# Windowed attention with a gated feed-forward: the mask as 64 more rows of the score contraction

## The chip, the core and the metric

One core of a Trainium2 chip runs the whole program. The metric is the device time of one execution in microseconds (us). TensorE (PE in the profile; its weight loads PEld) multiplies into PSUM banks, VectorE (DVE), ScalarE (ACT) and GpSimd (POOL) work on tiles, and SyncE (SP) issues all DMAs from one queue, in order.

## What is computed

```python
def attn(x, Wq, Wk, Wv, Wo):              # B=8, S=512, D=128, 16 heads of 8, window W=64
    q, k, v = heads(x @ Wq.T), heads(x @ Wk.T), heads(x @ Wv.T)
    key_idx = arange(S)[:, None] + arange(-W + 1, 1)      # the 64 last keys of every query
    valid = (key_idx >= 0) & (key_idx < S)
    scores = einsum("bhsd,bhswd->bhsw", q, k[key_idx]) / 8 ** 0.5
    p = softmax(where(valid, scores, -inf))
    return einsum("bhsw,bhswd->bhsd", p, v[key_idx]) @ Wo.T

def ffn(x):                               # 16 experts, 4 chosen by groups, and a shared one
    c = routed_weights(sigmoid(x @ gate_kernel))
    return einsum("ne,enh->nh", c, expert_ffn(x)) + shared_ffn(x)

xn = layernorm(x)
out = x + attn(xn) * silu(ffn(xn))
```

## The kernel before

There are two stages. **The feed-forward stage** goes through 8 batches of 512 tokens, each in 9 chunks of 128 hidden columns (f = 0 to 8). Between the chunks of one batch the engines do the preparation of the next batch, a piece per chunk (`misc`, `later`): its routing, and its projections Q (f = 2), K (f = 4) and V (f = 7). Each projection is split into three bf16 parts (`qk_part[n]`: the first by ScalarE, the rest by VectorE, the second by ScalarE, the third by GpSimd in `part3`). SyncE writes the parts to DRAM (`q_scr`, `k_scr`, `v_scr`; `parts_out`).

**The attention stage** takes 64 blocks of 64 queries, 8 per batch. A unit is 4 blocks (half a batch). For a unit SyncE loads the parts back (`load_stack`): `k_stack` and `q_stack` hold on 48 partitions the six products of parts that are summed, the other 80 partitions hold zeros (set once by GpSimd). There are two such pairs of tiles, u = 0 and 1, so a unit is refilled while the other is used. A refill is 9 DMAs, 3 for K with runs of 320 columns and 6 for Q of 8 partitions each; after them come 2 for the values (`load_values`).

Every step of TensorE (`step`) is, in this order: `scores` of block k, `values` of block k-3, `shift` of block k-1, one output matmul, a transpose, and `max_transpose` of block k, which waits for VectorE. `scores` fills two PSUM banks: for each, one matmul of 512 columns writes the mask (`mask_t`, `mask_first`, as weights, against the repeated identity `ident_q`), and 8 matmuls of 64 columns add the scores of 8 heads (L1063 and L1065). VectorE's step has `row_max` of both banks (L842), the denominators and sums of block k-3, `minus_max`, `normalise`, and one output piece (`gated` or `residual`, L890). ScalarE has the exponentials, GpSimd their low halves.

What sets the order: each engine's program is written out by hand and runs strictly in order, with semaphores between. On SyncE the refill of u = 0 stands behind a store that waits for the residual of step 3, and the one of u = 1 behind a store that waits for the residual of step 7 (`during`). At the end of the feed-forward stage SyncE waits until all parts are written and the last routing is done, then fills u = 0, its values, u = 1, its values.

Of the kernel before, what the change touches and what calls it, by code (L numbers as in the profile page):

```python
# [17 lines left out]
P = 128  # L18
# [18 lines left out]
PARTS = 3  # L37
# [6 lines left out]
STACK_LOADS = len(PRODUCTS) + len(K_RUNS)  # L44
HBUFS = 3
# [10 lines left out]
def build(nc, x, wq, wk, wv, wo, gate_k, gate_b, w_gate, w_up, w_down, sw_gate, sw_up, sw_down, out):  # L56
# [4 lines left out]
    k_scr = nc.dram_tensor("k_scr", (PARTS, HD, HEADS, BLK + BATCH * SEQ), bf16, kind="Internal").ap()  # L61
# [3 lines left out]
    with ctx:  # L65
# [33 lines left out]
        mask_t = sb("mask_t", [P, 2 * BLK], bf16)  # L99
        mask_first = sb("mask_first", [P, 2 * BLK], bf16)  # L100
        ident_q = sb("ident_q", [P, POS, BLK], bf16)
# [15 lines left out]
        qk_part = [sb(f"qk_part{n}", [P, PARTS, SEQ], bf16) for n in range(2)]  # L117
# [34 lines left out]
        k_stack = [sb(f"k_stack{u}", [P, HEADS, BLK + UNIT], bf16) for u in range(2)]  # L152
# [40 lines left out]
        part3_ok = [sem(f"part3_ok{n}") for n in range(PARTS)]  # L193
        scr_out = [sem(f"scr_out{n}") for n in range(3)]
# [19 lines left out]
        def heads_view(ap):  # L214
            return ap.rearrange("p (t h d) -> p t h d", t=TILES, h=HEADS)

# [15 lines left out]
        def _(sp):  # L232
# [22 lines left out]
            for n in range(PARTS):  # L255
                sp.dma_start(k_scr[n, :, :, 0:BLK].rearrange("d h t -> (d h) t"), zpad[:, 0:BLK]).then_inc(const_in, 16)
# [3 lines left out]
            def parts_out(b):  # L260
                for n, (scr, lead) in enumerate(((q_scr, 0), (k_scr, BLK))):
                    sp.wait_ge(part3_ok[n], b + 1)
                    for part in range(PARTS):
                        sp.dma_start(scr[part, :, :, bass.ds(b * SEQ + lead, SEQ)].rearrange("d h t -> h d t"),
                                     qk_part[n][:, part, :]).then_inc(scr_out[n], 16)
# [3 lines left out]
            with sp.Fori(0, BATCH) as b:  # L269
# [3 lines left out]
            sp.wait_ge(const_in, 16 * (PARTS + 1))  # L273
            sp.wait_ge(const_ok, 5)
            sp.wait_ge(comb_ok, BATCH)


            def load_stack(b, u, used):
                at = b * SEQ + u * UNIT
                if used is not None:  # L280
                    sp.wait_ge(score_ok, used)
                for r, part, count in K_RUNS:
                    sp.dma_start(k_stack[u][r * HD:(r + count) * HD, :, :],  # L283
                                 k_scr[part:part + count, :, :, bass.ds(at, BLK + UNIT)]
                                 .rearrange("n d h t -> (n d) h t")).then_inc(stack_in[u], 16)
                for r, (part, _) in enumerate(PRODUCTS):
                    sp.dma_start(q_stack[u][r * HD:(r + 1) * HD, :, :],  # L287
                                 q_scr[part, :, :, bass.ds(at, UNIT)]).then_inc(stack_in[u], 16)
# [41 lines left out]
        def _(pool):  # L330
# [27 lines left out]
            for u in range(2):  # L358
                then(nc.gpsimd.memset(k_stack[u][:, :, :].rearrange("r h t -> r (h t)").bitcast(f32), 0.0))
# [20 lines left out]
            def window_masks():  # L380
                then(nc.gpsimd.memset(mask_t[:, :], 0.0))
                then(nc.gpsimd.memset(mask_first[:, :], 0.0))
                then(nc.gpsimd.memset(mask_first[0:BLK, 0:BLK], NEG))
                then(nc.gpsimd.memset(ident_q[:, :, :], 0.0))

                for m, cols, base, step in ((mask_t, slice(0, BLK), -1, 1), (mask_t, slice(BLK, None), 0, -1),
                                            (mask_first, slice(BLK, None), 0, -1)):
                    then(nc.gpsimd.affine_select(out=m[0:BLK, cols], in_=m[0:BLK, cols], compare_op=ALU.is_ge, fill=NEG,
                                                 base=base, pattern=[[step, BLK]], channel_multiplier=-step))
                then(nc.gpsimd.affine_select(out=ident_q[:, :, :], in_=ident_q[:, :, :], compare_op=ALU.not_equal, fill=1.0,  # L390
                                             base=0, pattern=[[0, POS], [-1, BLK]], channel_multiplier=1))
                for p in range(2):
                    then(nc.gpsimd.memset(nm[p][:, :], 0.0))

            def pass2_constants(k):

                if k % 2 == 0 and k // 2 < PIECES:
                    rows_of_halves(k // 2)
                if k == 2 * PIECES:
                    window_masks()  # L400
                for u, at in enumerate((10, 12)):
                    if k == at:
                        ready = nc.gpsimd.memset(q_stack[u][:, :, :].rearrange("r h t -> r (h t)").bitcast(f32), 0.0)
                        ready.then_inc(const_ok, 1)

            def part3(n, b):
                pool.wait_ge(part2_ok[n], b + 1)
                if n < 2:
                    nc.gpsimd.tensor_tensor(qk_part[n][:, 2, :], rest[n], qk_part[n][:, 1, :], ALU.subtract).then_inc(part3_ok[n], 1)
# [60 lines left out]
        def _(act):  # L470
# [28 lines left out]
            def part1(n, b, src):  # L499
                act.wait_ge(proj_ok[n], b + 1)  # L500
                wait(act, scr_out[n], 16 * b * (PARTS if n < 2 else 1))
                if n < 2:
                    nc.scalar.activation(qk_part[n][:, 0, :], src[:, :], ACT.Copy,
                                         scale=HD ** -0.5 if n == 0 else 1.0).then_inc(part1_ok[n], 1)
                else:
                    nc.scalar.copy(v_tok[:, :, :, 0:HD], heads_view(src[:, :])).then_inc(part1_ok[n], 1)

            def part2(n, b):
                act.wait_ge(rest_ok[n], b + 1)
                if n < 2:  # L510
                    nc.scalar.copy(qk_part[n][:, 1, :], rest[n]).then_inc(part2_ok[n], 1)
                else:
                    nc.scalar.copy(v_tok[:, :, :, HD:2 * HD], heads_view(rest[2])).then_inc(part2_ok[n], 1)
# [111 lines left out]
        def _(dve):  # L625
# [128 lines left out]

            def part_rest(n, b, src):
                dve.wait_ge(part1_ok[n], b + 1)
                wait(dve, part3_ok[n], b)
                if n == 0:
                    nc.vector.scalar_tensor_tensor(out=rest[n], in0=src[:, :], scalar=HD ** -0.5, in1=qk_part[n][:, 0, :],
                                                   op0=ALU.mult, op1=ALU.subtract).then_inc(rest_ok[n], 1)  # L760
                elif n == 1:
                    nc.vector.tensor_tensor(rest[n], src[:, :], qk_part[n][:, 0, :], ALU.subtract).then_inc(rest_ok[n], 1)
                else:
                    nc.vector.tensor_tensor(heads_view(rest[n]), heads_view(src[:, :]), v_tok[:, :, :, 0:HD], ALU.subtract).then_inc(rest_ok[n], 1)
# [10 lines left out]
            def later(f, b, src=LOOP_BANKS):  # L775
# [12 lines left out]
                if f == 6:  # L788
                    combine(b)
                if f == 8:  # L790
# [137 lines left out]
        def _(pe):  # L928
# [125 lines left out]
            def scores(b, k):  # L1054
# [3 lines left out]
                for h in range(HALVES):  # L1058
# [113 lines left out]
```

## Time and profile before

| | before |
|---|---|
| device time, median of 3 runs | 516.07 us (512.03 to 517.72) |
| the profiled execution | 510.99 us, span 509.3 us |
| mean granted clock of TensorE | 0.943 |
| busy: PE / PEld | 420.7 / 329.2 us (83% / 65%) |
| busy: DVE / ACT / POOL | 428.3 / 300.0 / 315.2 us (84% / 59% / 62%) |
| DMA traffic | 37.00 MB in 61597 packets |

The feed-forward stage ends at about 282 us of the span, and the attention stage takes the rest. Busy time is the share in which an engine executes; what it waits for stands in the views of waits, and the order of events in the timelines. Times are from the span's start.

### The profile page before, as it was taken

Reading aid. Unit: us, or ns where it says so; the run is one execution under the profiler, and the core shown is the slowest. Engines: PE = TensorE matmul, PEld = TensorE weight load, DVE = VectorE, ACT = ScalarE, POOL = GpSimd, SP = SyncE. Lnnn points to the kernel's source line nnn. Section 1 sums busy time; section 2 is a strip of 40 time slices with the busy share of each in tenths; the row PEclk is TensorE's granted clock in tenths of the full one; section 3 lists DMA queues with packets and bytes.
Section 4 is the critical chain, followed back from the end, with each engine's and each line's share of the span. In section 5 each row is a group of like instructions: output and inputs, shape, how many; then the busy total and the mean of one; then the engine's idle time right before and its main releaser. Section 6 shows DMA issues by size and latency. Waiting matters only on the chain.

```text
span 509.3 us, 16156 instructions
## 1 busy us (share of the span) xinstructions
PE 420.7 (83%) x5405; PEld 329.2 (65%) x5468; DVE 428.3 (84%) x1107; ACT 300.0 (59%) x628; POOL 315.2 (62%) x284
## 2 busy tenths in 40 slices
PE   3667886989889987889889887888786979797895
PEld 3555664766758666567557676776675867586773
DVE  5889979978899788997975699989796979788894
ACT  3634463554445545455455687777575868677683
POOL 8678685555554555544455576666575767757573
PEclk9999889889897999989999999999798989999895
DMA  7631101101111011110227366666647475766600
GB/s 179 156 94 31 33 33 32 31 33 42 53 32 32 32 43 51 31 31 34 62 60 115 71 100 115 98 117 92 104 85 114 93 117 87 132 85 117 107 10 22
DMA packets 61597, 37.00 MB, mean 73 GB/s; under 512 B 8384, under 2 KB 61568, under 8 KB 61568
## 3 DMA queue, kind: packets, MB, share of 16 engines
q1 hardware_dynamic: 61568, 36.63, 37.4%
q8 instruction: 15, 0.25, 0.2%
q14 instruction: 14, 0.11, 0.1%
HBM read 24.85 MB, written 11.77 MB: 72 GB/s over the span
## 4 chain that ended last, share of the span: by engine, by line
DVE 34%; PE 19%; issue 14%; SPq 8%; DMA 7%; ACT 2%; DVEq 1%; POOL 0%; POOLq 0%; ACTq 0%
DMA q_stack<-q_scr 7%; DVE mx L842 5%; DVE sil L814 5%; SPq L287 4%; PE bank L933 3%; PE bank L934 3%; PE bank L935 3%; SPq L283 3%; PE bank L1065 2%; PE bank L1079 2%; DVE hid L816 2%; DVE c_rest L751 2%; DVE o_sum L870 1%; DVE c_tok L752 1%; PE bank L1000 1%
## 5 line engine op out<-in xcount | busy, mean ns | idle before, releaser
L428 POOL TENSOR_TENSOR h_lo<-hid,h_hi 128x512 fp32r<-128x512 f32 x72 | 92.9, 1290 | 101.4 <-ACT h_hi L560 98.9
L461 POOL TENSOR_TENSOR work<-hid,work 128x512 f16<-128x512 f32 x64 | 72.8, 1159 | 45.4 <-PE bank L1098 35.2
L842 DVE TRANSPOSE_TENSOR_REDUCE mx<-bank 128x16 f32<-128x512 f32 x128 | 84.6, 697 | 17.8 <-PE bank L1065 15.9
L461 POOL TENSOR_TENSOR work<-sil,work 128x512 f16<-128x512 f32 x64 | 72.8, 1158 | 28.2 <-PE bank L1098 15.3
L1065 PE MATMUL bank<-q_stack,k_stack 128*128 128x64 bf16 x1024 | 53.2, 197 | 22.9 <-DMA q_stack<-q_scr 17.0
L814 DVE TENSOR_TENSOR sil<-sil,bank 128x512 f32<-128x512 f32 x64 | 43.9, 685 | 30.0 <-PE bank L1000 19.5
L1079 PE MATMUL bank<-nm,head_row 128*128 128x32 bf16 x2048 | 61.9, 177 | 7.9 <-DVE nm L859 6.9
L1079 PEld LDWEIGHTS bank<-nm,head_row 128*128 128x128 bf16 x2048 | 55.9, 96 | 11.3 <-DVE nm L859 9.6
L554 ACT ACTIVATE sil<-bank 128x512 f32<-128x512 f32 x72 | 42.9, 595 | 28.8 <-PE bank L935 28.6
L1065 PEld LDWEIGHTS bank<-q_stack,k_stack 128*128 128x128 bf16 x1024 | 47.6, 101 | 17.4 <-issue 3.1
L560 ACT CAST h_hi<-hid 128x512 fp32r<-128x512 f32 x72 | 44.4, 616 | 23.6 <-DVE hid L816 22.1
L594 ACT ACTIVATE hid<-bank 128x512 f32<-128x512 f32 x64 | 34.7, 595 | 35.9 <-PE bank L1079 33.9
L933 PE MATMUL bank<-xt_hi,gate_hi 128*128 128x512 f32 x72 | 33.6, 467 | 19.9 <-DVE hid L816 18.3
L816 DVE TENSOR_TENSOR hid<-sil,bank 128x512 f32<-128x512 f32 x64 | 44.0, 687 | 2.2
L594 ACT ACTIVATE sil<-bank 128x512 f32<-128x512 f32 x64 | 34.7, 595 | 15.0 <-PE bank L1079 14.6
L1097 PE MATMUL bank<-v_win,work 128*128 128x50 bf16 x512 | 36.8, 188 | 2.5 <-POOL work L461 1.8
L933 PE MATMUL bank<-h_hi,dn_hi 128*128 128x512 f32 x72 | 37.0, 514 | 0.5 <-POOL h_lo L428 0.5
L601 ACT CAST work<-hid 128x512 f16<-128x512 f32 x64 | 36.4, 616 | 0.8
L601 ACT CAST work<-sil 128x512 f16<-128x512 f32 x64 | 36.4, 616 | 0.7
L1098 PE MATMUL bank<-v_win,work 128*128 128x50 bf16 x512 | 36.5, 187 | 0.0
L933 PEld LDWEIGHTS bank<-xt_hi,gate_hi 128*128 128x128 f32 x72 | 14.4, 200 | 29.8 <-DVE hid L816 25.6
L1097 PEld LDWEIGHTS bank<-v_win,work 128*128 128x128 f16 x512 | 31.1, 98 | 3.4 <-ACT work L611 2.7
(165 smaller groups left out, 1144.8 us busy)
## 6 DMA issues: line engine op xcount, KB each, us to landing
v_win<-v_scr SPq DMA_DIRECT2D x32, 200.0 KB, 3.7
q_stack<-q_scr SPq DMA_DIRECT2D x96, 64.0 KB
k_stack<-k_scr SPq DMA_DIRECT2D x16, 240.0 KB
v_scr<-v_tok SPq DMA_DIRECT2D x8, 400.0 KB, 2.7
q_scr<-qk_part SPq DMA_DIRECT2D x24, 128.0 KB, 2.5
k_scr<-qk_part SPq DMA_DIRECT2D x24, 128.0 KB, 2.3
k_stack<-k_scr SPq DMA_DIRECT2D x16, 160.0 KB
x_all<-in_L_attn_x SPq DMA_DIRECT2D x8, 256.0 KB, 4.6
```

Source lines behind the costliest of these rows:

```text
L428: nc.gpsimd.tensor_tensor(h_lo[h][:, :], hid[h][:, :], h_hi[h][:, :].bitcast(f32), ALU.subtract).then_inc(hlo_ok, 1)
L461: nc.gpsimd.tensor_tensor(p_lo[k], prob[k][:, :], p_hi[k], ALU.subtract).then_inc(plo_ok, 1)
L560: nc.scalar.copy(h_hi[h][:, :], hid[h][:, :]).then_inc(hhi_ok, 1)
L594: nc.scalar.activation(prob[at][:, :], ps_s[at][:, :], ACT.Exp).then_inc(prob_ok, 1)
L601: nc.scalar.copy(p_hi[at], prob[at][:, :]).then_inc(phi_ok, 1)
L814: nc.vector.tensor_tensor(sil[k % 2][:, :], sil[k % 2][:, :], ps_u[k % 2][:, :], ALU.mult).then_inc(su_ok, 1)
L816: nc.vector.tensor_tensor(h, sil[k % 2][:, :], ps_c[k % 2][:, :], ALU.mult).then_inc(hid_ok, 1)
L842: nc.vector.tensor_reduce(mx[k % 2][:, h * 2 * POS:(h + 1) * 2 * POS], ps_s[(k * HALVES + h) % SBANKS][:, :].rearrange("p (n q) -> p n q", ...
L933: mm(dst, a_hi, b_hi, start=start, stop=False)
L1065: last = mm(dst[:, pos * BLK:(pos + 1) * BLK], k_stack[u][:, head, at:at + 2 * BLK], q_stack[u][:, head, at:at + BLK], start=False, stop=T ...
L1079: last = mm(ps_s[(k * HALVES + h) % SBANKS][:, cols], head_row[:, h * 2 * POS + row, :], nm[k % 2][:, :], start=False, stop=True, skip_gro ...
L1097: mm(dst, p_hi[at][:, cols], v, start=True, stop=False)
```

## The change

The score matmuls contract over 112 rows instead of 128: 48 of products and 64 of mask. The 64 mask rows of `k_stack` hold the mask of a block (row r is query r), those of `q_stack` an identity, so that one matmul per head gives scores and mask together; the mask matmuls are gone, and the first head's matmul starts the bank.

For that each block has its own 128 key columns (64 of the previous block, 64 of its own) in `k_stack`, where neighbouring blocks shared columns before. `k_scr` holds the keys in this doubled form: a new tile `k_win` keeps the three parts of K in the right halves, and a new VectorE copy, `previous_blocks` at f = 7, fills the left halves with the block before. SyncE writes K out after that copy (`pair_ok`).

The mask and identity rows are the same for all batches. GpSimd builds them once (`mask_u`, `ident_q`), and 5 new DMAs (`load_windows`) copy them, repeated for 16 heads, into the four stack tiles ahead of the first fill. TensorE waits for them (`window_in`) before the first scores. GpSimd no longer zeroes the stacks, and the loop of `parts_out` is written out.

```diff
     def parts_out(b):
+        sp.wait_ge(pair_ok, b + 1)
+        for part in range(PARTS):
+            sp.dma_start(k_scr[part, :, :, bass.ds(b * SEQ * 2, SEQ * 2)].rearrange("d h t -> h d t"),
+                         k_win[:, part, :, :].rearrange("p w t -> p (w t)")).then_inc(scr_out[1], 16)
...
+    def load_windows(u):
+        for blk, count, rows in ((0, 1, mask_u[u][:, 0:1, :]), (1, UNIT_BLOCKS - 1, mask_u[u][:, 1:, :])) if u == 0 else \
+                ((0, UNIT_BLOCKS, mask_u[u][:, :, :]),):
+            sp.dma_start(k_stack[u][ROWS:STACK_ROWS, :, blk:blk + count, :].rearrange("r h w t -> r h (w t)"),
+                         rows.rearrange("r w t -> r (w t)").unsqueeze(1).to_broadcast([BLK, HEADS, count * 2 * BLK])).then_inc(window_in, 16)
+        sp.dma_start(q_stack[u][ROWS:STACK_ROWS, :, :],
+                     ident_q[:, :, :].rearrange("r w t -> r (w t)").unsqueeze(1).to_broadcast([BLK, HEADS, UNIT])).then_inc(window_in, 16)
...
     def load_stack(b, u, used):
-            sp.dma_start(k_stack[u][r * HD:(r + count) * HD, :, :],
-                         k_scr[part:part + count, :, :, bass.ds(at, BLK + UNIT)]
+            sp.dma_start(k_stack[u][r * HD:(r + count) * HD, :, :, :].rearrange("r h w t -> r h (w t)"),
+                         k_scr[part:part + count, :, :, bass.ds(2 * at, 2 * UNIT)]
...
+            for u in range(2):
+                load_windows(u)
             for u in range(2):
                 load_stack(0, u, None)
...
-            for u in range(2):
-                then(nc.gpsimd.memset(k_stack[u][:, :, :].rearrange("r h t -> r (h t)").bitcast(f32), 0.0))
...
-                for u, at in enumerate((10, 12)):
-                    if k == at:
-                        ready = nc.gpsimd.memset(q_stack[u][:, :, :].rearrange("r h t -> r (h t)").bitcast(f32), 0.0)
...
+            def previous_blocks(b):
+                dve.wait_ge(part3_ok[1], b + 1)
+                nc.vector.tensor_copy(k_win[:, :, 1:, 0:BLK], k_win[:, :, 0:BLOCKS - 1, BLK:2 * BLK]).then_inc(pair_ok, 1)
...
-                    mask = mask_first if k == 0 else mask_t
-                    mm(dst[:, :], mask[:, :], ident_q[:, :, :].rearrange("r h q -> r (h q)"), start=True, stop=True)
                     for pos, head in enumerate(heads(h)):
-                        last = mm(dst[:, pos * BLK:(pos + 1) * BLK], k_stack[u][:, head, at:at + 2 * BLK],
-                                  q_stack[u][:, head, at:at + BLK], start=False, stop=True, skip_group_check=True)
+                        last = mm(dst[:, pos * BLK:(pos + 1) * BLK], k_stack[u][0:STACK_ROWS, head, k % UNIT_BLOCKS, :],
+                                  q_stack[u][0:STACK_ROWS, head, at:at + BLK], start=(pos == 0), stop=True, skip_group_check=True)
...
                 if k == DOWN_LAG - 1:
                     pe.wait_ge(hid_ok, BATCH * CHUNKS)
+                    pe.wait_ge(window_in, 16 * 5)
                     scores(0, 0)
```

On SyncE's queue, where the feed-forward stage ends, these DMAs stood in a row before (the last part of the values, then the two fills; shapes are partitions x heads x columns):

```order
33 L267 DMA v_scr<-v_tok 128x4x400
34 L269 REGISTER_ALU
35 L269 COMPARE_AND_BRANCH
36 L283 DMA k_stack<-k_scr 24x16x320
37 L283 DMA k_stack<-k_scr 16x16x320
38 L283 DMA k_stack<-k_scr 8x16x320
39 L287 DMA q_stack<-q_scr 8x16x256 x6
40 L295 DMA v_win<-v_scr 128x2x400 x2
```

At the same place of the changed program (the last K and V, then the windows and the first fill) there stands now:

```order
39 L277 DMA k_scr<-k_win 16x8x1024 x3
40 L280 DMA v_scr<-v_tok 128x4x400
41 L294 DMA k_stack<-mask_u 64x16x128
42 L294 DMA k_stack<-mask_u 64x16x384
43 L296 DMA q_stack<-ident_q 64x16x256
44 L294 DMA k_stack<-mask_u 64x16x512
45 L296 DMA q_stack<-ident_q 64x16x256
46 L304 DMA k_stack<-k_scr 24x16x512
47 L304 DMA k_stack<-k_scr 16x16x512
48 L304 DMA k_stack<-k_scr 8x16x512
49 L308 DMA q_stack<-q_scr 8x16x256 x6
```

Five DMAs have come in ahead of the first fill, and the K loads of every fill have rows of 512 columns in place of 320.

On TensorE, at the start of the attention stage (the last `down` of the feed-forward stage is the three matmuls on h_hi and h_lo), the program before has:

```order
750 L1063 MATMUL bank<-ident_q,mask_first 128x512
751 L1065 MATMUL bank<-q_stack,k_stack 128x64 x8
752 L1063 MATMUL bank<-ident_q,mask_first 128x512
753 L1065 MATMUL bank<-q_stack,k_stack 128x64 x8
754 L933 MATMUL bank<-h_hi,dn_hi 128x512
755 L934 MATMUL bank<-h_lo,dn_hi 128x512
756 L935 MATMUL bank<-h_hi,dn_lo 128x512
757 L1072 MATMUL bank<-ident,mx 32x128
```

The changed program has in the same place:

```order
750 L1090 MATMUL bank<-q_stack,k_stack 128x64 x16
751 L960 MATMUL bank<-h_hi,dn_hi 128x512
752 L961 MATMUL bank<-h_lo,dn_hi 128x512
753 L962 MATMUL bank<-h_hi,dn_lo 128x512
754 L1097 MATMUL bank<-ident,mx 32x128
```

The mask matmuls between the score matmuls are gone, here and in all 64 blocks; the rest of TensorE's order is the same.

On VectorE, in the feed-forward stage at f = 7 and 8 of the first loop turn (products of chunk 7, product of chunk 8, then the routing weights for the next batch), the changed program has one new instruction, which was not there before:

```order
101 L841 TENSOR_TENSOR sil<-sil,bank 128x512
102 L843 TENSOR_TENSOR hid<-sil,bank 128x512
103 L778 COPY k_win<-k_win 128x3x7x64
104 L839 TENSOR_TENSOR hid<-sil,bank 128x512
105 L770 CAST c_tok<-comb 128x4x16
106 L771 TENSOR_TENSOR c_rest<-comb,c_tok 128x64
```

The copy stands between the product of chunk 7 and that of chunk 8, once for each batch.

## Rows read from the trace of the kernel before

**Rows 1.** Stages: us, busy PE PEld DVE ACT POOL (instructions), PEclk, DMA share, GB/s

```profile
0.00:20.00 20.00, 10.41 (x39) 8.95 (x40) 13.89 (x54) 10.25 (x18) 16.55 (x21) 1.00 0.93 211
263.00:282.00 19.00, 18.54 (x80) 13.54 (x79) 10.99 (x16) 10.08 (x18) 11.81 (x10) 1.00 0.69 107
310.00:480.00 170.00, 141.71 (x3397) 119.69 (x3448) 147.18 (x447) 124.78 (x297) 111.84 (x100) 0.94 0.65 105
```

**Rows 2.** Who waited for whom, of the whole run: us in total, times, longest

```profile
DVE mx L842 <- PE bank L1065: 15.9, 7, 3.6
PE bank L1065 <- DMA q_stack<-q_scr: 17.0, 6, 4.0
```

**Rows 3.** Timeline of VectorE, steps of the attention stage: start, us, what, idle before

```profile
342.84 1.31 DVE L842 TRANSPOSE_TENSOR_REDUCE mx<-bank 128x16 f32<-128x512 f32 x2
...
345.84 1.31 DVE L842 TRANSPOSE_TENSOR_REDUCE mx<-bank 128x16 f32<-128x512 f32 x2
...
360.88 1.47 DVE L842 TRANSPOSE_TENSOR_REDUCE mx<-bank 128x16 f32<-128x512 f32 x2 [1.99 <-PE bank L1065]
```

**Rows 4.** Timeline of the SyncE queue, one refill of a unit: start, us, issues

```profile
345.77 0.37 SPq L302 DMA_DIRECT2D out_x<-work  x1
346.39 2.37 SPq L283 DMA_DIRECT2D k_stack<-k_scr  x3
348.86 4.77 SPq L287 DMA_DIRECT2D q_stack<-q_scr  x6
```

**Rows 5.** Chain of waits in order of time, end of the same refill

```profile
352.95 6.63 DMA q_stack<-q_scr
359.58 0.53 issue
```

**Rows 6.** Stretches of the first fill and of that refill, columns as rows 1

```profile
265.00:286.40 21.40, 20.69 (x143) 15.01 (x143) 11.98 (x21) 10.92 (x19) 11.01 (x9) 1.00 0.74 122
348.00:349.60 1.60, 1.60 (x57) 1.48 (x56) 1.54 (x7) 1.51 (x5) 0.43 (x2) 1.00 0.86 183
349.60:354.80 5.20, 3.82 (x88) 3.03 (x87) 5.14 (x13) 3.52 (x9) 4.13 (x4) 1.00 0.74 71
```

**Rows 7.** Timeline of TensorE behind the refill

```profile
360.56 0.61 PE L1063 MATMUL bank<-ident_q,mask_first 128*128 128x512 bf16 x1
360.96 0.64 PE L1065 MATMUL bank<-q_stack,k_stack 128*128 128x64 bf16 x8
...
363.74 0.42 PE L1072 MATMUL bank<-ident,mx 128*32 128x128 f32 x1
```

**Rows 8.** Timeline of the SyncE queue, end of the feed-forward stage

```profile
260.49 0.40 SPq L267 DMA_DIRECT2D v_scr<-v_tok  x1
263.35 2.47 SPq L283 DMA_DIRECT2D k_stack<-k_scr  x3
...
271.28 2.89 SPq L283 DMA_DIRECT2D k_stack<-k_scr  x3
```

**Rows 9.** Timeline of TensorE, start of the attention stage

```profile
282.97 0.38 PE L1063 MATMUL bank<-ident_q,mask_first 128*128 128x512 bf16 x1
283.19 0.40 PE L1065 MATMUL bank<-q_stack,k_stack 128*128 128x64 bf16 x8
```

**Rows 10.** Timeline of VectorE and GpSimd around chunk 8 of one batch

```profile
194.87 0.69 DVE L812 TENSOR_TENSOR hid<-sil,bank 128x512 f32<-128x512 f32 x1
195.47 0.19 DVE L750 CAST c_tok<-comb 128x64 bf16<-128x64 f32 x1
195.66 1.29 POOL L428 TENSOR_TENSOR h_lo<-hid,h_hi 128x512 fp32r<-128x512 f32 x1 [1.43 <-ACT h_hi L560]
195.69 1.34 DVE L751 TENSOR_TENSOR c_rest<-comb,c_tok 128x64 f32<-128x64 f32 x1
```

**Rows 11.** Timeline of GpSimd and VectorE at a memset of the old stacks

```profile
84.09 1.80 POOL L403 MEMSET q_stack<- 128x2048 f32 x1
84.78 1.14 DVE L705 TENSOR_SCALAR g_rank<-g_rank 128x16 f32<-128x16 f32 x1
```

More of the change, by code:

```diff
@@ L97, in build @@
         warm = sb("warm", [P, 1], f32)
-        mask_t = sb("mask_t", [P, 2 * BLK], bf16)
-        mask_first = sb("mask_first", [P, 2 * BLK], bf16)
-        ident_q = sb("ident_q", [P, POS, BLK], bf16)
+        mask_u = [sb(f"mask_u{u}", [BLK, UNIT_BLOCKS, 2 * BLK], bf16) for u in range(2)]
+        ident_q = sb("ident_q", [BLK, UNIT_BLOCKS, BLK], bf16)
         head_row = sb("head_row", [P, HALF_ROWS, P], bf16)
@@ L116, in build @@
         xt_lo = [sb(f"xt_lo{p}", [P, SEQ], f32r) for p in range(2)]
-        qk_part = [sb(f"qk_part{n}", [P, PARTS, SEQ], bf16) for n in range(2)]
+        q_part = sb("q_part", [P, PARTS, SEQ], bf16)
+        k_win = sb("k_win", [P, PARTS, BLOCKS, 2 * BLK], bf16)
         work = sb("work", [P, 8 * SEQ], f32)
@@ L151, in build @@
         q_stack = [sb(f"q_stack{u}", [P, HEADS, UNIT], bf16) for u in range(2)]
-        k_stack = [sb(f"k_stack{u}", [P, HEADS, BLK + UNIT], bf16) for u in range(2)]
+        k_stack = [sb(f"k_stack{u}", [P, HEADS, UNIT_BLOCKS, 2 * BLK], bf16) for u in range(2)]
         v_win = [sb(f"v_win{u}", [P, 2, UNIT_BLOCKS // 2, HEADS * VC], bf16) for u in range(2)]
@@ L215, in heads_view, with qk_part, by_block @@
             return ap.rearrange("p (t h d) -> p t h d", t=TILES, h=HEADS)
+        def qk_part(n, part):
+            if n == 0:
+                return q_part[:, part, :].rearrange("p (w t) -> p w t", t=BLK)
+            return k_win[:, part, :, BLK:2 * BLK]
+        def by_block(ap):
+            return ap.rearrange("p (w t) -> p w t", t=BLK)
         def loop(eng, body, n):
@@ L254, in _ @@
             sp.wait_ge(const_ok, 2)
-            for n in range(PARTS):
-                sp.dma_start(k_scr[n, :, :, 0:BLK].rearrange("d h t -> (d h) t"), zpad[:, 0:BLK]).then_inc(const_in, 16)
             sp.dma_start(v_scr[0:BLK, :], zpad[0:BLK, :]).then_inc(const_in, 16)
             def parts_out(b):
[L261 to L265, printed above, removed]
+                sp.wait_ge(part3_ok[0], b + 1)
+                for part in range(PARTS):
+                    sp.dma_start(q_scr[part, :, :, bass.ds(b * SEQ, SEQ)].rearrange("d h t -> h d t"),
+                                 q_part[:, part, :]).then_inc(scr_out[0], 16)
+                sp.wait_ge(pair_ok, b + 1)
+                for part in range(PARTS):
+                    sp.dma_start(k_scr[part, :, :, bass.ds(b * SEQ * 2, SEQ * 2)].rearrange("d h t -> h d t"),
+                                 k_win[:, part, :, :].rearrange("p w t -> p (w t)")).then_inc(scr_out[1], 16)
                 sp.wait_ge(part3_ok[2], b + 1)
@@ L268, in parts_out @@
                              v_tok[:, :, :, :].rearrange("p t h c -> p t (h c)")).then_inc(scr_out[2], 16)
-            with sp.Fori(0, BATCH) as b:
+            for b in range(BATCH):
                 parts_out(b)
@@ L357, in _ @@
             pool.wait_ge(const_ok, 3)
-            for u in range(2):
-                then(nc.gpsimd.memset(k_stack[u][:, :, :].rearrange("r h t -> r (h t)").bitcast(f32), 0.0))
+            then(nc.gpsimd.memset(k_win[:, :, 0, 0:BLK], 0.0))
             def weights_low(n):
@@ L380, in window_masks @@
             def window_masks():
-                then(nc.gpsimd.memset(mask_t[:, :], 0.0))
-                then(nc.gpsimd.memset(mask_first[:, :], 0.0))
-                then(nc.gpsimd.memset(mask_first[0:BLK, 0:BLK], NEG))
+                for u in range(2):
+                    then(nc.gpsimd.memset(mask_u[u][:, :, :], 0.0))
                 then(nc.gpsimd.memset(ident_q[:, :, :], 0.0))
[L386 to L389, printed above, removed]
+                for u in range(2):
+                    for cols, base, step in ((slice(0, BLK), -1, 1), (slice(BLK, None), 0, -1)):
+                        then(nc.gpsimd.affine_select(out=mask_u[u][:, :, cols], in_=mask_u[u][:, :, cols], compare_op=ALU.is_ge, fill=NEG,
+                                                     base=base, pattern=[[0, UNIT_BLOCKS], [step, BLK]], channel_multiplier=-step))
+                then(nc.gpsimd.memset(mask_u[0][:, 0, 0:BLK], NEG))
                 then(nc.gpsimd.affine_select(out=ident_q[:, :, :], in_=ident_q[:, :, :], compare_op=ALU.not_equal, fill=1.0,
-                                             base=0, pattern=[[0, POS], [-1, BLK]], channel_multiplier=1))
+                                             base=0, pattern=[[0, UNIT_BLOCKS], [-1, BLK]], channel_multiplier=1))
                 for p in range(2):
-                    then(nc.gpsimd.memset(nm[p][:, :], 0.0))
+                    last = nc.gpsimd.memset(nm[p][:, :], 0.0)
+                    if p == 0:
+                        then(last)
+                last.then_inc(const_ok, 1)
             def pass2_constants(k):
@@ L510, in part2 @@
                 if n < 2:
-                    nc.scalar.copy(qk_part[n][:, 1, :], rest[n]).then_inc(part2_ok[n], 1)
+                    nc.scalar.copy(qk_part(n, 1), by_block(rest[n])).then_inc(part2_ok[n], 1)
                 else:
@@ L789, in later @@
                     combine(b)
+                if f == 7:
+                    previous_blocks(b)
                 if f == 8:
```

18 lines of the change are left out of this document (10 added, 8 removed).

## Prediction

> **What bounds the kernel now.** First the table of stages. In the attention stage (310 to 480 us) VectorE is busy for 147.18 of 170 us and TensorE for 141.71; the DMA share is 0.65 [rows 1]. Busy shares do not tell which of the two leads, so next comes VectorE's timeline. A step runs from one pair of `row_max` to the next, 342.84 to 345.84, 3.0 us, and neither row has idle time in front of it [rows 3]: VectorE goes from one instruction to the next, and the scores are there before it asks. Only the first block of a batch is different: at 360.88 VectorE has stood idle for 1.99 us. The view of waits says how often: VectorE waits for L1065 15.9 us in 7 times, and TensorE for the refill of `q_stack` 17.0 us in 6 [rows 2].
>
> Then the refill itself. Behind a store, SyncE issues 3 K loads from 346.39 and 6 Q loads from 348.86, 7 us of issuing [rows 4]. The chain shows the last Q load landing 6.63 us after its issue began, at 359.58 [rows 5]: 13.2 us from first issue to landing. While it travels, the transfer is fast in the first 1.6 us (183 GB/s), then 71 GB/s for 5.2 us with the engines at 0.74 [rows 6]. So the transfers are behind the issues, and what is added to them comes out at the landing. The attention stage is VectorE's steps, plus a wait for a refill once per batch.
>
> The seam of the stages: SyncE starts the first fill at 263.35 and that of u = 1 at 271.28 [rows 8], and TensorE does the first scores at 282.7 [rows 9] without a wait for data. If the fill takes 13.2 us as the refill, it lands at 276.6: 6 us of slack.
>
> **The change part by part.**
>
> *Mask matmuls gone.* Each costs 0.22 us at the full clock (282.97 to the next piece at 283.19 [rows 9]), 128 of them 28 us of TensorE. In the steps this is covered by VectorE [rows 3], so nothing; in the first steps of the stage, where VectorE has no denominators yet, up to 4 x 0.22 us can show: -1. Behind a refill TensorE leads: there the spacing is 0.40 us (360.56 to 360.96 [rows 7]), that of the lower clock level (1.2 and not 2.4 GHz), as TensorE had stood still. One mask matmul lies ahead of the first scores and one ahead of the max transposition at 363.74. That is 0.4 us at least and 0.8 at most; I take 0.6 per refill.
>
> *Wider K loads.* 48 rows x 16 heads x 192 more columns x 2 bytes are 0.295 MB more per unit; the number of runs stays. At 183 GB/s this is 1.6 us, at the mean of the first fill (122 GB/s) 2.4 us, at 71 GB/s 4.2 us [rows 6]; if the count of runs sets the time and not their length, nothing. I take 1.9 us, near the fast stretch, since half of the K bytes go in the one DMA that is issued first. Net of the mask matmuls: 1.3 us per refill. One refill per batch is waited for, and six were [rows 2]; with the fill of batch 1, which had little slack, 7: +9. The ends are 7 x (0 - 0.6) = -4 and 7 x (4.2 - 0.4) = +27. What is queued behind the waiting scores on TensorE is the whole step, `values` and `shift` of older blocks too, so ScalarE and GpSimd stop with it. The refill of u = 1 grows as well, but its use moves back by as much.
>
> *Windows.* 64 rows x 16 heads x (128 + 384 + 256 + 512 + 256) columns x 2 bytes = 3.15 MB go ahead of the first K load on the same queue. No transfer from SBUF to SBUF is in the trace. The nearest rows: 211 GB/s when the inputs come in [rows 1] gives 14.9 us, 183 gives 17.2, 122 gives 25.8 [rows 6]. I take 17.2, since the windows use 64 partitions, more than a Q load's 8 and less than the inputs' 128. The fill of u = 0 then lands at 263.35 + 17.2 + 13.2 + 1.9 = 295.7, less 2 us as its issues go out while the windows travel: 293.7, 11 us after 282.7. The fill of u = 1 is needed four steps later and comes another us late: +12. The ends are +8 (211 GB/s, all other slack used) and +20 (122 GB/s). To vanish, the windows would have to pass within the 6 us of slack, 520 GB/s; the fastest row has 211. Behind the new wait TensorE holds back the last `down` too, which is needed only six steps later.
>
> The Trainium skill has a rule against this term: SBUF — State Buffer, in its summary of rules for kernel authors, puts SBUF-to-SBUF transfers at 436 GB/s. By it the windows would take 7.2 us (an estimate from that page) and the sum would be 10 us lower; no run here shows such a transfer yet.
>
> *The copy at f = 7.* 3 x 7 x 64 = 1344 bf16 elements, SBUF to SBUF. The nearest rows: a cast of 64 elements 0.19 us, a product of 512 elements 0.69 us [rows 10], so 0.19 to 1.8 us; I take 0.8. It delays the product of chunk 8 and the routing weights behind it. But there VectorE waits for GpSimd anyway: `c_rest`, 64 elements, takes 1.34 us because GpSimd's `h_lo` starts at 195.66 and holds it up [rows 10]. So I let half of it show: 8 x 0.4 = +3.2, ends 0 and +14. Its own wait, for the third part of K, which GpSimd makes at f = 5, should be over. If it were not, the K and V stores and the first fill, all behind it on SyncE, would be late by as much.
>
> The Trainium skill has a price for it: by VectorE: DVE Perf Modes, the side-by-side for 2048 bf16 elements, a copy of this kind takes 0.69 us, so some 0.5 us for 1344 (an estimate from that page), and the sum would be 1 us lower.
>
> *Memsets gone.* While a `q_stack` memset ran (84.09, 1.80 us), VectorE's `g_rank`, 16 elements, took 1.14 us [rows 11]. Two such: -1.6 (ends 0 and -3). The `k_stack` memsets at the start, the larger masks in the first turn, the longer K stores and the unrolled loop I cost at nothing: GpSimd waits for weights there, and the V store at 260.49 [rows 8] comes after the K store in either kernel. Without that cover each costs an us or so.
>
> **Sum.** -1 + 9 + 12 + 3.2 - 1.6 = +21.6 us. On the profiled execution, 510.99 us (span 509.3 and 1.7 around it), that is 532.6. That execution lies 1% under the median of the runs shown, 516.07; carried over to the median it is 537.7, and I forecast 537.
>
> **Rivals.**
> *A. TensorE leads the steps.* Then the 28 us come off, and 516 + 21.6 - 28 = 510, not slower. It needs VectorE to stand in front of `row_max` in every step; for it speaks that TensorE is busy almost as long [rows 1], against it that VectorE's waits for L1065 are 7 and not 128 [rows 2]. It decides if over 17 us, 0.13 per mask matmul, come off. Chance 0.12, half of it over 1% faster.
> *B. Longer runs cost nothing,* because each run costs its handling: the K term is -4 in place of +9, 524.5 us. For it speaks the slow stretch, 71 GB/s with busy engines [rows 6], against it 183 GB/s just before. 0.12.
> *C. The windows hide:* copied within SBUF, they pass in the slack and the term is 0, 525.5 us. It needs 520 GB/s. 0.08, and with B together (512.5) another 0.05. By the Trainium skill's rule on SBUF-to-SBUF transfers above the windows would cost about a us, the side of C.
> *D. The clock.* TensorE has less to do and stands still longer at each refill. If the lower level, which rows 7 show for two pieces, held for a quarter of the 64 steps: TensorE's 2.5 us per step (141.71/170 x 3.0), less 0.44, would double to 4.1 and lead VectorE's 3.0 by 1.1 us, +18, 555 us. For it speaks 0.94 in this stage [rows 1], against it that most of the stage is at the full level. 0.08.
>
> **How the numbers follow.** The forecast has 0.55. Under 511 us (over 1% faster, about what a measurement of this kernel can tell from no change) lie half of A and some of B with C: 0.08. Within 1%, 511 to 521, lie the rest of these and the low edge of B and C: 0.12. Slower: 0.80. The range 520 to 554 leaves out A, B with C, and half of D, some 0.2. Its low end takes in B or C alone, its high end windows at 122 GB/s with K at 2.4 us.
>
> **What would show it.** In the profile of the changed kernel: (1) TensorE's first scores near 294 us and not 283, with a wait for `window_in` or the first fill; if they are at 283 to 285, C. (2) Batches in the attention stage about 1.3 us longer than before, with VectorE's waits for scores still about 7 and longer, and a landing later than 13.2 us after the first issue; if the landing is as before, B. (3) VectorE's step outside the refills still 3.0 us; if it is 2.6, A. (4) The copy in the row of `previous_blocks`: about 0.8 us; batches of the feed-forward stage longer by 0.4. (5) The granted clock near 0.94; clearly lower is D. The prediction is wrong altogether if the seam does not move and the steps get shorter.

## The result and the profile after

The changed kernel takes 581.01 us (median of 10 runs, 575.04 to 591.58), the kernel before in runs beside it 514.24 us (508.88 to 521.48): ratio 1.126, 95% interval 1.120 to 1.133. Slower was forecast, but 537 us, and 554 at most. Ratios are of the fast runs alone, since some executions of any kernel here take one or two per cent longer, so a ratio can differ a little from that of the medians. The profiled execution took 583.24 us, 72.3 more than the 510.99 of before.

| | before | after |
|---|---|---|
| profiled execution | 510.99 us | 583.24 us |
| first scores of the attention stage | 282.7 us | 306.9 us |
| attention stage, to the end of the span | 226.6 us | 274.6 us |
| mean granted clock of TensorE | 0.943 | 0.841 |
| busy: PE / DVE | 420.7 / 428.3 us | 433.7 / 429.8 us |
| DMA traffic | 37.00 MB in 61597 packets | 47.96 MB in 66366 packets |

So 24.2 us are lost at the seam of the two stages and 48.0 in the attention stage. Busy times hardly moved (TensorE's did not fall with the 128 mask matmuls, at a lower mean clock); the loss is waiting. The view of waits of the changed kernel, as [rows 2] (in total, times, longest):

```profile
PE bank L1090 <- DMA q_stack<-q_scr: 77.6, 15, 19.1
DVE mx L869 <- PE bank L1090: 71.4, 15, 21.8
```

TensorE waited 6 times for a refill before, for 17.0 us in all; now it waits 15 times for 77.6 us, two of them for the first fills, and VectorE waits behind it. The longest is the one at the seam. SyncE's timeline there, as [rows 8], and the first scores on TensorE, as [rows 9]:

```profile
265.12 0.38 SPq L280 DMA_DIRECT2D v_scr<-v_tok  x1
268.55 1.42 SPq L294 DMA_DIRECT2D k_stack<-mask_u  x2
270.02 1.37 SPq L296 DMA_DIRECT2D q_stack<-ident_q  x1
271.43 2.51 SPq L294 DMA_DIRECT2D k_stack<-mask_u  x1
273.99 4.05 SPq L296 DMA_DIRECT2D q_stack<-ident_q  x1
278.07 8.76 SPq L304 DMA_DIRECT2D k_stack<-k_scr  x3
286.88 5.06 SPq L308 DMA_DIRECT2D q_stack<-q_scr  x6
```

```profile
306.89 1.01 PE L1090 MATMUL bank<-q_stack,k_stack 112*128 112x64 bf16 x16 [19.10 <-DMA q_stack<-q_scr]
```

And the table of stages, columns as [rows 1]; the first two lines are the windows travelling, and the first fill behind them:

```profile
270.00:288.00 18.00, 17.34 (x73) 12.34 (x72) 9.27 (x14) 8.96 (x16) 11.03 (x9) 1.00 0.97 185
288.00:306.00 18.00, 0.00 (x0) 0.00 (x0) 0.00 (x0) 0.00 (x0) 0.01 (x1) 0.57 0.89 86
310.00:480.00 170.00, 124.24 (x2852) 106.64 (x2849) 127.41 (x378) 109.17 (x253) 95.88 (x85) 0.79 0.75 106
```

The windows fill the DMA engines (0.97) for 18 us at 185 GB/s. Then for another 18 us nothing computes, while the first fill comes in at 86 GB/s. In the attention stage all engines are less busy than in [rows 1], VectorE 127 us of 170 instead of 147.

Now one refill in the attention stage. SyncE, as [rows 4]:

```profile
371.01 0.37 SPq L323 DMA_DIRECT2D out_x<-work  x1
371.65 2.66 SPq L304 DMA_DIRECT2D k_stack<-k_scr  x3
374.41 5.18 SPq L308 DMA_DIRECT2D q_stack<-q_scr  x6
...
385.62 2.41 SPq L304 DMA_DIRECT2D k_stack<-k_scr  x3
388.13 7.48 SPq L308 DMA_DIRECT2D q_stack<-q_scr  x6
...
402.87 2.37 SPq L304 DMA_DIRECT2D k_stack<-k_scr  x3
```

The end of that refill in the chain, as [rows 5], and the scores behind it and behind the next ones on TensorE:

```profile
378.88 9.80 DMA q_stack<-q_scr
```

```profile
388.80 1.03 PE L1090 MATMUL bank<-q_stack,k_stack 112*128 112x64 bf16 x16 [4.95 <-DMA q_stack<-q_scr]
404.01 1.03 PE L1090 MATMUL bank<-q_stack,k_stack 112*128 112x64 bf16 x16 [3.03 <-DMA q_stack<-q_scr]
...
554.14 1.03 PE L1090 MATMUL bank<-q_stack,k_stack 112*128 112x64 bf16 x16 [6.93 <-DMA q_stack<-q_scr]
```

VectorE's steps in between, as [rows 3]:

```profile
376.36 1.31 DVE L869 TRANSPOSE_TENSOR_REDUCE mx<-bank 128x16 f32<-128x512 f32 x2
...
379.21 1.31 DVE L869 TRANSPOSE_TENSOR_REDUCE mx<-bank 128x16 f32<-128x512 f32 x2
...
382.19 1.31 DVE L869 TRANSPOSE_TENSOR_REDUCE mx<-bank 128x16 f32<-128x512 f32 x2
...
389.44 1.31 DVE L869 TRANSPOSE_TENSOR_REDUCE mx<-bank 128x16 f32<-128x512 f32 x2 [4.42 <-PE bank L1090]
```

Each tile pair goes round a loop: 388.80, scores on the new data; 402.87, four steps later, its next refill begins; then the refill. The four steps mostly take 14.1 us, the refill from first issue to scores 18.6 us (mean of the last 12; 371.65 to 388.80 is 17.2). That makes 32.7 us, and the batches are 33.1 apart (388.80 to 554.14 is ten units of 16.5). The same loop before, first and last of six waits on TensorE:

```profile
333.11 0.40 PE L1065 MATMUL bank<-q_stack,k_stack 128*128 128x64 bf16 x8 [2.38 <-DMA q_stack<-q_scr]
...
470.66 0.40 PE L1065 MATMUL bank<-q_stack,k_stack 128*128 128x64 bf16 x8 [2.42 <-DMA q_stack<-q_scr]
```

Five batches in 137.6 us, 27.5 each: 13.2 of refill from first issue to scores (mean of the six) and the 14.3 that remain for the steps. The steps stayed, the refill grew by 5.4 us. Of the 48 us of the stage, these five batches (371.51 to 534.85 now, from the same timeline) give 25.8, the two ahead of them, where TensorE did not wait before, 14.2, and the last one to the end 8.0.

### The profile page after: what moved, and what is told of

Read it like the earlier page. It is cut to its first block, busy times and chain, and to the rows that moved or that the text cites. A ratio compares the mean times of both kernels' runs of the same rounds, so it can differ in the third digit from the quotient of the medians.

```text
span 581.5 us, 15835 instructions
## 1 busy us (share of the span) xinstructions
PE 433.7 (75%) x5340; PEld 342.9 (59%) x5340; DVE 429.8 (74%) x1115; ACT 300.4 (52%) x628; POOL 308.9 (53%) x282
## 2 busy tenths in 40 slices
DMA packets 66366, 47.96 MB, mean 82 GB/s; under 512 B 9056, under 2 KB 63264, under 8 KB 66336
## 4 chain that ended last, share of the span: by engine, by line
DVE 26%; DMA 17%; PE 16%; SPq 15%; issue 11%; ACT 1%; DVEq 1%; POOL 0%; POOLq 0%; ACTq 0%
DMA q_stack<-q_scr 16%; SPq L308 6%; SPq L304 5%; DVE sil L841 4%; DVE mx L869 3%; PE bank L960 3%; PE bank L961 3%; PE bank L962 3%; PE bank L1090 1%; PE bank L1104 1%; DVE hid L843 1%; DVE o_sum L897 1%; DVE e_rank L749 1%; DVE g_gt L723 1%; PE bank L1027 1%
## 5 line engine op out<-in xcount | busy, mean ns | idle before, releaser
L1090 PE MATMUL bank<-q_stack,k_stack 112*128 112x64 bf16 x1024 | 57.4, 216 | 78.2 <-DMA q_stack<-q_scr 77.6
L1090 PEld LDWEIGHTS bank<-q_stack,k_stack 112*128 112x128 bf16 x1024 | 49.2, 113 | 87.7 <-issue 77.1
L1104 PE MATMUL bank<-nm,head_row 128*128 128x32 bf16 x2048 | 63.4, 181 | 9.2 <-DVE nm L886 8.2
L1104 PEld LDWEIGHTS bank<-nm,head_row 128*128 128x128 bf16 x2048 | 57.7, 99 | 13.0 <-DVE nm L886 11.7
L960 PE MATMUL bank<-xt_hi,gate_hi 128*128 128x512 f32 x72 | 35.1, 487 | 20.9 <-DVE hid L843 19.4
L1122 PE MATMUL bank<-v_win,work 128*128 128x50 bf16 x512 | 43.0, 200 | 4.3 <-POOL work L481 1.3
L1123 PE MATMUL bank<-v_win,work 128*128 128x50 bf16 x512 | 42.3, 199 | 0.0
L1122 PEld LDWEIGHTS bank<-v_win,work 128*128 128x128 f16 x512 | 36.4, 107 | 8.9 <-ACT work L631 2.7
L1123 PEld LDWEIGHTS bank<-v_win,work 128*128 128x128 f16 x512 | 36.6, 107 | 0.0
```

The source lines that it names most:

```text
L960: mm(dst, a_hi, b_hi, start=start, stop=False)
L1090: last = mm(dst[:, pos * BLK:(pos + 1) * BLK], k_stack[u][0:STACK_ROWS, head, k % UNIT_BLOCKS, :], q_stack[u][0:STACK_ROWS, head, at:at + ...
L1104: last = mm(ps_s[(k * HALVES + h) % SBANKS][:, cols], head_row[:, h * 2 * POS + row, :], nm[k % 2][:, :], start=False, stop=True, skip_gro ...
L1122: mm(dst, p_hi[at][:, cols], v, start=True, stop=False)
L1123: last = mm(dst, p_lo[at][:, cols], v, start=False, stop=True)
```

## The experiments

The question is what makes the refill 5.4 us longer, when 1.9 were expected for its bytes. In the expectations theory W (width) says that it is the added bytes, at a rate nearer the slow stretch of [rows 6]; theory P (pitch) says that it is the distance of the rows in DRAM (16384 bytes now). Further rivals are the place of the runs in SBUF, other traffic in the same queue, the mask matmuls and TensorE's clock. Ratios are to the kernel before on the same chip, with 95% intervals.

**The bytes alone.** The kernel before, but every K load takes 512 columns instead of 320; what is computed stays.

```diff
-        k_stack = [sb(f"k_stack{u}", [P, HEADS, BLK + UNIT], bf16) for u in range(2)]
+        k_stack = [sb(f"k_stack{u}", [P, HEADS, 2 * UNIT], bf16) for u in range(2)]
...
-                                 k_scr[part:part + count, :, :, bass.ds(at, BLK + UNIT)]
+                                 k_scr[part:part + count, :, :, bass.ds(at, 2 * UNIT)]
...
```

> The kernel before with K loads of 512 columns per run in place of 320 (the 192 more are not used), rows 9216 bytes apart. Bytes as in the changed kernel, mask matmuls still there. Theory P: the refill grows by 1 to 3 us, 520 to 535 us. Theory W: as in the changed kernel without its seam, 545 to 565 us.

553.18 us, ratio 1.072 (1.062 to 1.082). No windows, no copy, mask matmuls still there. Its waits:

```profile
PE bank L1066 <- DMA q_stack<-q_scr: 42.3, 16, 7.6
DVE mx L843 <- PE bank L1066: 38.9, 16, 7.0
```

Theory W's range held, P's did not. Both pairs of tiles are now waited for, and the refill takes 17.0 us (mean of the 14 behind the first fills). The wider loads alone carry over half of the loss. Not all of that is bytes in a lone refill: the six refills that begin after the scores on the previous one take 16.1 us, the eight that begin before them, with two refills in the queue, 17.6. The six are all of u = 1 and seven of the eight of u = 0, so this reading is an argument and not a proof.

**Half of them.** As above, but runs of 416 columns.

```diff
-                    sp.dma_start(k_stack[u][r * HD:(r + count) * HD, :, :],
-                                 k_scr[part:part + count, :, :, bass.ds(at, BLK + UNIT)]
+                    sp.dma_start(k_stack[u][r * HD:(r + count) * HD, :, 0:416],
+                                 k_scr[part:part + count, :, :, bass.ds(at, 416)]
...
```

> The kernel before with K loads of 416 columns per run, half of the step from 320 to 512 (the 96 more are not used; tiles and rows in DRAM as in the run with 512). If the time goes with the bytes: half of that run's 36 us, 528 to 542 us. If it only starts once the refill of u = 1 is waited for too: under 527 us.

537.79 us, ratio 1.052 (1.041 to 1.063); refill 15.2 us (mean of the ten that are waited for, to the mask matmul just ahead of the scores). With 320, 416 and 512 columns the refill takes 13.2, 15.2 and 17.0 us: it grows with the bytes, 3.8 us for 0.295 MB, or 78 GB/s. In the six that do not begin in another refill it is 2.9 us, or 102 GB/s. Neither is near the 183 GB/s of [rows 6]. The refill of [rows 4] in the kernel before, over its whole length and behind the stretches of [rows 6], columns as there:

```profile
346.40:359.60 13.20, 9.64 (x245) 7.99 (x244) 12.13 (x36) 10.06 (x24) 9.19 (x9) 0.97 0.71 106
354.80:359.60 4.80, 2.68 (x68) 2.10 (x67) 3.99 (x15) 4.02 (x11) 3.03 (x3) 0.91 0.83 140
```

From first issue to landing the queue moves 106 GB/s, with a store and the loads of values that run in it. At that rate the added bytes take 2.8 us, about what the refills that begin alone show.

**The place in SBUF.** The tile 512 columns wide, the loads 320 as before.

```diff
-        k_stack = [sb(f"k_stack{u}", [P, HEADS, BLK + UNIT], bf16) for u in range(2)]
+        k_stack = [sb(f"k_stack{u}", [P, HEADS, 2 * UNIT], bf16) for u in range(2)]
...
-                    sp.dma_start(k_stack[u][r * HD:(r + count) * HD, :, :],
+                    sp.dma_start(k_stack[u][r * HD:(r + count) * HD, :, 0:BLK + UNIT],
```

> The kernel before with the k_stack tiles 512 columns wide per head, of which the loads still write 320: the place in SBUF of the wide loads without their bytes. If the bytes cost the time: as before, 508 to 520 us. If the layout in SBUF costs it: 540 us or more.

515.70 us, ratio 1.002 (0.997 to 1.007): nothing. So it is what is loaded, and not where it lies.

**The distance of rows in DRAM**, first in the kernel before, then taken back in the changed one.

```diff
-    k_scr = nc.dram_tensor("k_scr", (PARTS, HD, HEADS, BLK + BATCH * SEQ), bf16, kind="Internal").ap()
+    k_scr = nc.dram_tensor("k_scr", (PARTS, HD, HEADS, 2 * BATCH * SEQ), bf16, kind="Internal").ap()
```

> The kernel before with one edit: the rows of k_scr lie 16384 bytes apart and not 8320 (unused columns behind the keys). Loads still have 320 columns. Theory P: the refills slow down by several us, 535 to 565 us. Theory W: nothing changes, 510 to 520 us.

515.28 us beside 517.65: no change that shows, at runs of 640 bytes.

```diff
-    k_scr = nc.dram_tensor("k_scr", (PARTS, HD, HEADS, BATCH * SEQ * 2), bf16, kind="Internal").ap()
+    k_scr = nc.dram_tensor("k_scr", (PARTS, HD, HEADS, BATCH * SEQ * 2 + BLK), bf16, kind="Internal").ap()
```

> The changed kernel with one edit: every (part, dim, head) row of k_scr in DRAM gets 64 unused columns, so that the rows lie 16512 bytes apart and no longer 16384. Runs, bytes and DMAs stay the same. Theory P (the distance of the rows in DRAM makes the K loads slow): the refill lands about 2 to 3 us later than before the change instead of 8, batches in the attention stage 28 to 29 us, time 530 to 550 us. Theory W (60% more bytes make them slow): nothing changes, 575 to 590 us.

572.99 us, ratio 1.096 (1.082 to 1.110), against 1.126 (1.120 to 1.133) of the changed kernel. That is just under the range of theory W, far from that of P, and eleven of its refills take 18.1 us in the mean, beside 18.6. At runs of 1024 bytes the distance seems to cost up to 3%; the two ratios come from different chips, so I take it as a smaller share whose size stays open.

**Other traffic.** The changed kernel without the reloads of values.

```diff
-                    sp.wait_ge(pv_ok, used)
+                    return
...
```

> The changed kernel with the values of the first batch kept for all (each later load of values, 0.8 MB per batch, is left out); the K and Q loads stay. Theory T (all that the DMA queue has to move sets a batch, some 105 GB/s): up to 7 us per batch come off, 525 to 545 us. Theory L (only the K and Q loads of a refill themselves, from issue to landing, set it): 565 to 580 us.

574.52 us, ratio 1.122 (1.112 to 1.132), not clearly different from 1.126. Theory T, that all bytes of the queue count alike, fell. In this profile the last 12 refills take 17.0 us and not 18.6, so the loads of values may carry a small part.

**The mask matmuls.** The kernel before without them.

```diff
-                    mm(dst[:, :], mask[:, :], ident_q[:, :, :].rearrange("r h q -> r (h q)"), start=True, stop=True)
...
```

> The kernel before with the 128 mask matmuls left out (the mask is not applied); everything else stays. Theory D (the refills' DMAs set the length of a batch in the attention stage): at most 0.6 us per refill show, 509 to 517 us. Rival A (TensorE leads the steps): 28 us come off, 485 to 495 us.

509.12 us, ratio 0.990 (0.979 to 1.000). What the change takes away is worth about 1%, 2% at most, not the 28 us of TensorE that it stands for.

**The windows.** First left out of the changed kernel, with the contraction over 48 rows.

```diff
-            for u in range(2):
-                load_windows(u)
...
+                        last = mm(dst[:, pos * BLK:(pos + 1) * BLK], k_stack[u][0:ROWS, head, k % UNIT_BLOCKS, :],
+                                  q_stack[u][0:ROWS, head, at:at + BLK], start=(pos == 0), stop=True, skip_group_check=True)
...
```

> The changed kernel without the mask: the five window DMAs and the wait for them are left out, and the score matmuls contract over 48 rows. Both theories: the first fill starts at its old place, so the 18 us in which the windows travel (270 to 288 us of the span) come off the seam, less the slack that the first fill had: first scores 12 to 18 us earlier, time 562 to 570 us; the refills stay as slow as in the changed kernel. If the seam's delay came from the K and Q loads behind the windows alone, 575 or more.

563.83 us, ratio 1.091 (1.081 to 1.101). Then kept, but issued after the fourth batch of the feed-forward stage:

```diff
+                if b == 3:
+                    sp.wait_ge(const_ok, 4)
+                    for u in range(2):
+                        load_windows(u)
...
```

> The changed kernel with the five window DMAs issued after the fourth batch of the feed-forward stage and not at its end; refills as in the changed kernel. If the seam's delay is the windows' transfer alone, first scores at 288 to 292 us of the span in place of 307, 560 to 568 us, as without windows. If the wider first fill makes the seam late by itself, first scores still at 298 or later, 570 us or more.

561.04 us, ratio 1.093 (1.082 to 1.105). Its first scores:

```profile
290.06 0.63 PE L1092 MATMUL bank<-q_stack,k_stack 112*128 112x64 bf16 x16 [2.39 <-DMA q_stack<-q_scr]
```

Gone or early, the windows' place at the seam is worth the same, 3.3 to 3.6 points of ratio, 17 to 18 us; in these profiles the first scores come 17 to 20 us sooner (290.06 and 287.13 for 306.89). The change still loses 9% without it. The profile without windows also has a lower clock in the attention stage than the changed kernel, and yet less time:

```profile
310.00:480.00 170.00, 127.67 (x2759) 106.44 (x2755) 128.51 (x373) 105.62 (x249) 94.69 (x84) 0.72 0.75 104
```

**The form of the refill.** DRAM holds all six products of Q and K (48 rows), so a refill is 2 DMAs and not 9, with the same bytes. In the kernel before:

```diff
-                for r, part, count in K_RUNS:
...
-                for r, (part, _) in enumerate(PRODUCTS):
...
+                sp.dma_start(k_stack[u][0:NP * HD, :, :],
+                             k_scr[:, :, :, bass.ds(at, BLK + UNIT)].rearrange("n d h t -> (n d) h t")).then_inc(stack_in[u], 16)
+                sp.dma_start(q_stack[u][0:NP * HD, :, :],
+                             q_scr[:, :, :, bass.ds(at, UNIT)].rearrange("n d h t -> (n d) h t")).then_inc(stack_in[u], 16)
...
```

> The kernel before with the 48 rows of products written out in DRAM (each part stored as often as it is used), so that a refill is 2 DMAs of 48 rows in place of 9 of 8 to 24 rows; the refill's bytes stay the same, the writes of the feed-forward stage double. Theory B (the bytes of a refill set its time, about 105 GB/s): the refill still takes 13 us but for some issuing, 505 to 518 us. Theory S (the number of DMAs and the few partitions of each set it): the refill lands 6 to 9 us after its issue, no waits for it, batches of 23.5 to 24.5 us, 480 to 492 us.

495.17 us, ratio 0.961 (0.953 to 0.970): faster than both kernels, and a little above the 480 to 492 of theory S. One refill to the next of the same tiles, on SyncE, and the attention stage:

```profile
374.71 0.61 SPq L283 DMA_DIRECT2D k_stack<-k_scr  x1
375.42 0.59 SPq L285 DMA_DIRECT2D q_stack<-q_scr  x1
...
398.37 0.61 SPq L283 DMA_DIRECT2D k_stack<-k_scr  x1
```

```profile
310.00:480.00 170.00, 157.68 (x3839) 127.69 (x3836) 162.23 (x500) 139.85 (x335) 126.84 (x112) 1.00 0.73 110
```

A batch is 23.7 us, eight steps of 3.0, and TensorE no longer waits for a refill; the clock is at its upper level in all of this stretch. The same edit in the changed kernel:

```diff
-                for r, part, count in K_RUNS:
...
-                for r, (part, _) in enumerate(PRODUCTS):
...
+                sp.dma_start(k_stack[u][0:ROWS, :, :, :].rearrange("r h w t -> r h (w t)"),
+                             k_scr[:, :, :, bass.ds(2 * at, 2 * UNIT)].rearrange("n d h t -> (n d) h t")).then_inc(stack_in[u], 16)
...
```

> The changed kernel with the same: refills of 2 DMAs of 48 rows. Theory B: the refills stay at 16 us and more, 570 to 585 us. Theory S: refills of 8 to 10 us are covered again, the attention stage falls to 205 us and only the windows' delay at the seam stays, 505 to 520 us.

534.11 us, ratio 1.033 (1.023 to 1.044), where 505 to 520 was expected: a miss. Refills take about 12 us instead of 18.6, but they are still waited for. With it the early windows, and rows of `k_scr` 64 columns further apart:

```diff
+    k_scr = nc.dram_tensor("k_scr", (NP, HD, HEADS, BATCH * SEQ * 2 + BLK), bf16, kind="Internal").ap()
...
+                if b == 3:
+                    sp.wait_ge(const_ok, 4)
+                    for u in range(2):
+                        load_windows(u)
...
```

> As the run before, with the windows loaded after the fourth batch of the feed-forward stage and not at its end, and the rows of k_scr 64 columns farther apart. Theory S: the seam goes too, 485 to 500 us, within 2% of the kernel before with 48 rows: without the refills and the seam the mask rows would cost only the copy. Theory B: 555 to 570 us.

522.08 us, ratio 1.012 (1.004 to 1.021), where 485 to 500 was expected: that missed too. Its refills take 12.2 us, and TensorE still waits for them 9 times, about 1.1 us each:

```profile
PE bank L1090 <- DMA q_stack<-q_scr: 10.2, 9, 2.0
```

So with the better refill on either side, the mask as rows still costs 27 us (522 to 495). In the later units the doubled K is just too long to hide, and the loop of steps and refill leads again, with units 13.0 us apart (401.80 to 466.72 on TensorE are five) against 11.8. Over the last ten units before the final one that is 11.9 us of the 25.5 between the two profiles, by VectorE's first `row_max` of each unit. A further 5.4 us are there at the first scores (287.74 and 282.35), 7.0 come in the first five units, mostly without a wait for a refill, and 1.2 at the end; what causes those was not tried.

## Why the prediction missed

Right: the direction, the place (the refill loop and the seam), and that the mask matmuls are worth next to nothing. Wrong: the size, by 3, most of all in the term on the K loads: +9 was forecast, and the attention stage lost 48.0.

**Wider K loads, +9 predicted.** The step that failed: "I take 1.9 us, near the fast stretch, since half of the K bytes go in the one DMA that is issued first." In the kernel before, the wider loads made the refill 3.8 us longer (13.2, 15.2, 17.0 us for 320, 416, 512 columns), and in the changed kernel it was 5.4, beyond the upper bound of 4.2. [rows 6] held 183 and 71 GB/s, and neither is the refill's rate: from first issue to landing it moves 106 GB/s. By that the added bytes cost 2.8 us, and 2.9 were measured where a refill begins alone. That half of the K bytes go first did not bring the price down to the fast stretch. By the wider loads alone the term is about +36 us (1.072); the rest of the stage's 48 is open between the row distance in DRAM, up to 3%, the loads of values, and refills that now overlap.

**"The refill of u = 1 grows as well, but its use moves back by as much."** This failed with it: 16 waits in the kernel with 512 columns, 15 in the changed one, first fills included, at both tile pairs. The next refill begins at 385.62, before the previous one's scores at 388.80, so two refills share the queue. Of the last 12, nine take 16.4 to 19.0 us; the three of 20.9 to 23.2 begin 2.7 to 5.6 us before the scores on the one ahead. That the overlap makes them long is read from this, and no run takes it away alone.

**Mask matmuls, -0.6 per refill.** Four steps and the refill's issue went from 14.3 to 14.1 us. Small, as said. Rival A is out: the run without mask matmuls gained about 1%, not 28 us.

**Windows, +12 predicted.** The mechanism was right, but the first scores come at 306.9 where about 294 was forecast, 13.2 us later than the sum behind it, 293.7. Three steps add up to that. The first window is issued at 268.55, where the sum began at 263.35: 5.2 us. The windows, 17.2 us in the forecast at 183 GB/s, have the last one landing at 289.0, 15.0 us after its own issue at 273.99 and 20.4 after the first (185 GB/s while the engines are at 0.97): 3.2 us. The first fill ends 17.9 us later, and not 13.1 (13.2 + 1.9 - 2): 4.8 us. Their place is worth 17 to 18 us. Rival C is out. The rule of the Trainium skill that spoke for it (SBUF — State Buffer, summary of rules for kernel authors: 436 GB/s from SBUF to SBUF) doesn't hold for these copies: 185 GB/s here, with the DMA share at 0.97, and the measurement decides.

**The copy, +3.2.** The timeline of VectorE has it shorter than the 0.8 us taken:

```profile
261.83 0.62 DVE L778 COPY k_win<-k_win 128x1344 bf16<-128x1344 bf16 x1
262.36 0.67 DVE L839 TENSOR_TENSOR hid<-sil,bank 128x512 f32<-128x512 f32 x1
```

By the Trainium skill (VectorE: DVE Perf Modes, the side-by-side) an estimate was 0.5 us; the 0.62 measured lie between the two. What the copy costs the kernel is not clear of the spread: the first DMA after the V store begins at 268.55 instead of 263.35, but also at 268.80 in a kernel without the copy (416 columns) and at 265.39 in one with it (no windows). Over all profiles the last V store is issued at 258.2 to 266.0 in the seven without the copy and at 262.3 to 266.7 in the seven with it, 2.3 us apart in the mean. That takes in the memsets too, whose -1.6 no run shows by itself.

**Rival B** (longer runs cost nothing) is out by the runs with 416 and 512 columns. **Rival D**, the clock: it did fall, to 0.79 in 310 to 480. The score matmuls of a block take 1.03 us behind a wait; of those without one about half take 0.76 or less, the others up to 1.06. But the steps did not follow it. VectorE's step outside the refills stayed at 2.9 to 3.0 us, as forecast, and the four steps of TensorE at 14.1. In the run without windows the clock is lower still, 0.72, and the attention stage shorter (270.3 us beside 274.6); in the kernel before with 48 rows, where no refill is waited for, it is 1.00.

## What to carry to other kernels

Where a buffer is refilled by a fixed loop (use it, refill it, use it again), write the loop down: steps plus refill time, for each buffer, and compare it with the steps alone. Once the refill is in that loop, every added microsecond of it is paid in every turn; price added bytes at the rate of the whole refill, from first issue to landing (106 GB/s here, 2.8 us), not at its fastest stretch, and expect more where a longer refill comes to overlap the next one (17.6 beside 16.1 us in the kernel with 512 columns). Then look at the refill's form before its bytes: 2 loads over 48 rows in place of 9 over 8 to 24 gained 4%, where all that the change takes away was worth about 1%.

## What was not expected of the hardware

The K loads into 8 to 24 partitions took added bytes (runs of 640 to 1024) at only 78 GB/s (102 where a refill began alone), while copies of the windows on the same queue, into 64 partitions, moved at 185 GB/s. The same bytes in 2 loads of 48 partitions landed some 9.5 us after the first issue (the Q load 8.8 us after its own, in the median), where 9 loads took 13.2. Two things changed at once there, the time to issue (7.2 us for nine, 1.3 for two) and the partitions of one load; no run tells them apart. The Trainium skill (SBUF — State Buffer, Door 1: The DMA port swizzle) says that the rate depends on how many of SBUF's 16 ports a load's partitions reach; that would fit, but no run here shows the ports.
